# A graph attention layer and an FP4 feed-forward layer in one kernel: weight centring ahead of the edge tables, merges split up, bf16 blanks, and products of zeros in four pauses of TensorE

## The chip, the cores and the metric

The kernel runs on one core of a Trainium2 chip. The metric is device time in microseconds (us) from launch to end. TensorE (PE) multiplies matrices into eight PSUM banks, VectorE (DVE) and ScalarE (ACT) work element by element, GpSimd (POOL) issues the indirect gathers and a few powers, SyncE (SP) issues all other DMAs. Each engine runs its own instructions in the order in which they are written, and waits on semaphores that other engines raise.

## The reference, cut to what matters

```python
ms = mean(x**2); x = x * rsqrt(ms + EPS) * rms_w; x = x @ W_down       # x: layer-normed, 1250 x 1024 -> 256
xl, xr = (x @ Wl), (x @ Wr)                                            # 4 heads of 64
msg = xl[src] + xr[dst]                                                # 20,000 edges, sorted by dst, and self loops
e = einsum(where(msg > 0, msg, 0.2 * msg), att)
p = exp(e - segment_max(e, dst)[dst]);  alpha = p / segment_sum(p, dst)[dst]
x = x0 + segment_sum(alpha * xl[src], dst) @ W_up                      # first residual
xn = layernorm(x)                                                      # then the FP4 feed-forward layer:
h = silu(fp4(xn) @ fp4(w_gate).T) * (fp4(xn) @ fp4(w_up).T)            # blocks of 16 rounded to the FP4 grid
out = x + fp4(h) @ fp4(w_down).T                                       # second residual
```

## The kernel before

The 1250 nodes are ten blocks of 125, loaded in five chunks of 250. The work has four stages. All engines are written out by hand; nothing plans them.

**Start.** SP loads `w_down` and the RMS weights, then the edge lists (`src`, `dst`), `att`, and for each chunk c the columns `xT` (L385), once `Wl` (L387), and the rows `x` (L388, L389). DVE first builds tables from the edge lists: how many block ends each tile of 128 edges passes (L709 to L718), the tile of each step (L721, L723). Then it centres the down projection's weights: `column_sum` is their mean over the inputs, weighted by the RMS weight (L728 to L733); PE adds it up over the partitions (L1200, `sums_ready`), and DVE subtracts it (L737, `wd_ready`), so that the product of raw x with these weights is that of x minus its mean. Then come the segment tables (L741 to L754, `tables_ready`), the sums of `Wl` with `att` (L760, L762, `line_ready`), and `norm_of(c)`, which needs the rows of chunk c: statistics (L769, L770), a power on POOL, and a Newton step (L775 to L778, `r_ready`). `ends_ready` says that the first and last segments of each pair row stand in `carry` (L860 to L862); PE shifts them (L1246), and DVE builds the gates for the later scans (L867 to L890).

PE computes `hidden_rows(c)` (L1218: h of a chunk, two halves of eight products) and `left_rows(c)` (L1229: xl of two blocks); ACT copies h out (`h_out`) and scales xl by the row norm (`xl_out`). SP stores xl in a table in HBM; when all of it is stored, POOL starts.

**Gathers and scores.** POOL gathers the xl rows of 166 steps of 128 edges (L460), in order, each waiting only for the landing of the gather four before it. PE, ACT and DVE score the steps two at a time, and DVE quantises the feed-forward weights in between.

**First joint.** PE transposes the scores (L1363), DVE runs segmented maxima by scans (L989, L990), PE turns the runs' ends (L1372, L1375, L1376; `runs_turned`), DVE merges them (L1003 to L1009; `max_ready` at L1012), PE turns the maxima back (L1381), DVE subtracts (L1016), ACT exponentiates. PE clears six PSUM banks by products of zeros, "blanks": banks 3 to 5 by f32 zeros (L1389), banks 0 to 2 by bf16 zeros (L1395). Then PE sums weighed rows by block: `sum_rows` (L1403) needs `weighted_ready` from DVE's `weigh_source` (L1022, L1032), `sum_parts` (L1412) needs the denominators' bf16 parts.

**Second joint and feed-forward part.** `attend(n)` merges sums and self loops of two blocks on DVE (three operations, L1091, L1093, L1095; `attended_ready`). For a block b, `turn_attended` (PE) and `attended_out` (ACT) transpose it, `project_up` (L1450) multiplies by W_up in two halves, `first_residual` (L1102) adds x, `half_statistics` (L1106), `variance` and `normaliser` (with a power on POOL) give the norm, ACT's `normalise` (L633) applies it, `quantise_x` (L792 to L805, with ACT's `below_x`, L638, in the middle) rounds to FP4. PE turns that (`turn_xq`, L1459), ACT copies it (`xqT_out`), `gate_up` (L1470) multiplies, DVE's `hidden` quantises the product, `turn_hq` and `down` (L1490) give the second residual (L1142). In a loop over ten blocks these run staggered: DVE's turn b takes `quantise_x(b + 1)`, `first_residual(b + 3)`, `hidden(b)`, `second_residual(b - 1)`.

`UP_BANKS` says which PSUM banks `project_up` writes; blocks from 3 on use bank 4 for both halves, so that the second half waits until DVE has read the first.

## Time and profile before

| | |
|---|---|
| median of 3 runs | 650.23 us (649.03 to 651.11) |
| profiled execution | 649.34 us, span from first to last instruction 647.3 us |
| busy: PE, DVE | 549.0 us (85%), 511.4 us (79%) |
| busy: ACT, POOL | 217.8 us (34%), 184.3 us (28%) |
| mean granted clock of TensorE | 0.955 of 2.4 GHz |

Busy shares are means over stages with different limits; the table tells only that no engine is busy throughout. Times in the rows below are microseconds from the span's start. In a timeline, the bracket at the end of a row is the engine's idle time before it and what ended it. PEclk is the granted clock as a share of 2.4 GHz; it has two levels, 0.5 and 1.0.

### The profile page before, as it was taken

What the parts mean: (1) busy time and instruction counts of PE and PEld (TensorE: products, weight loads), DVE (VectorE), ACT (ScalarE), POOL (GpSimd) and SP (SyncE); (2) the same over time, 40 slices, a digit from 0 to 9 for tenths busy, and PEclk for the clock granted to TensorE, in tenths of its full rate; (3) what the DMA queues carried; (4) which work ended last, traced back from release to release, by engine and by line L of the source; (5) the groups of instructions that cost most, each with busy time, mean ns of one, the idle gap of its engine ahead of it and who ended that gap; (6) DMA issues with size and microseconds to landing.
All of it is one profiled execution on the core that took longest, in us unless ns stands there. A gap on an engine that the chain in (4) does not pass through costs nothing.

```text
span 647.3 us, 8655 instructions
## 1 busy us (share of the span) xinstructions
PE 549.0 (85%) x2264; PEld 386.9 (60%) x2265; DVE 511.4 (79%) x925; ACT 217.8 (34%) x533; POOL 184.3 (28%) x188
## 2 busy tenths in 40 slices
PE   1999788777788879996499999785699999999996
PEld 0788566655566657774268888633355555555552
DVE  4866859999988896565778888678989999999834
ACT  1011514444454445442265555212312222212210
POOL 0000477777777777772000000001000000000000
PEclk9999979999999989998589999986989999999999
DMA  9995435555455544331000069910001110111112
GB/s 237 231 213 131 115 100 150 160 155 148 140 168 153 141 110 119 107 106 49 1 0 0 0 146 241 284 59 0 0 1 32 33 32 1 32 32 33 32 33 63
DMA packets 33548, 61.28 MB, mean 95 GB/s; under 512 B 5103, under 2 KB 22124, under 8 KB 33522
## 3 DMA queue, kind: packets, MB, share of 16 engines
q1 hardware_dynamic: 25554, 38.85, 23.5%
q0 software_dynamic: 7968, 22.11, 12.7%
q8 instruction: 13, 0.21, 0.1%
q14 instruction: 13, 0.11, 0.1%
HBM read 50.20 MB, written 10.75 MB: 94 GB/s over the span
## 4 chain that ended last, share of the span: by engine, by line
PE 50%; POOL 25%; DVE 11%; issue 9%; DMA 3%; ACT 1%; SPq 1%; ACTq 0%; DVEq 0%; POOLq 0%
POOL arena L460 25%; PE psum L1403 13%; PE psum L1470 12%; PE psum L1490 8%; PE psum L1218 6%; PE psum L1450 5%; DMA arena<-xl_table,idx 2%; PE psum L1229 1%; PE psum L1459 1%; PE psum L1412 1%; PE psum L1389 1%; DVE arena L803 1%; DVE arena L804 1%; DVE arena L805 1%; DVE stats L1106 1%
## 5 line engine op out<-in xcount | busy, mean ns | idle before, releaser
L460 POOL DMA_INDIRECT arena<-xl_table,idx x166 | 173.5, 1045 | 61.4 <-issue 50.7
L1297 PE MATMUL psum<-xr_all,onehotT 125*128 x332 | 94.2, 407 | 38.7 <-ACT onehotT L530 28.0
L1470 PE MATMUL psum<-arena 128*125 128x352 f32 x320 | 99.0, 469 | 0.8 <-ACT arena L643 0.8
L1297 PEld LDWEIGHTS psum<-xr_all,onehotT 125*128 125x128 f32 x332 | 57.9, 194 | 60.0 <-issue 52.8
L1303 PE MATMUL psum<-arena,slide 128*128 (+1 forms) x332 | 89.0, 389 | 1.4 <-DMA arena<-xl_table,idx 1.4
L1403 PE MATMUL psum<-arena,scratch 128*125 (+1 forms) x332 | 88.5, 406 | 1.0 <-DVE arena L1032 1.0
L468 POOL TENSOR_TENSOR r_y<-r_a,r_half 125x1 f32<-125x1 f32 x10 | 6.6, 658 | 284.0 <-DVE r_a L1111 284.0
L1470 PEld LDWEIGHTS psum<-arena 128*125 128x125 f32 x320 | 61.4, 192 | 39.5 <-issue 8.0
L925 DVE SCALAR_TENSOR_TENSOR msg<-psum,att_row 128x512 f32<-128x512 f32 x83 | 56.4, 679 | 34.2 <-PE psum L1303 34.1
L1303 PEld LDWEIGHTS psum<-arena,slide 128*128 128x128 f32 x332 | 64.2, 194 | 13.1 <-DMA arena<-xl_table,idx 2.5
L1403 PEld LDWEIGHTS psum<-arena,scratch 128*125 128x125 f32 x332 | 57.1, 191 | 7.8 <-issue 2.1
L1032 DVE TENSOR_TENSOR arena<-arena,xr_all (+1 forms) x83 | 56.8, 688 | 0.5
L934 DVE TENSOR_REDUCE score<-msg 128x520 f32 (+1 forms) x83 | 56.5, 682 | 0.0
L539 ACT ACTIVATE msg<-psum 128x8 f32<-128x8 f32 x83 | 15.3, 184 | 121.2 <-DVE msg L925 121.1
L1490 PE MATMUL psum<-arena 128*125 128x512 f32 (+1 forms) x120 | 53.4, 594 | 1.3 <-ACT arena L659 1.3
L1450 PE MATMUL psum<-arena 128*125 128x512 f32 x80 | 40.6, 639 | 8.5 <-DVE arena L1102 5.8
L527 ACT ACTIVATE scratch<-psum,part_no 125x256 f32<-125x256 f32 x83 | 39.1, 472 | 1.8 <-issue 1.5
L1490 PEld LDWEIGHTS psum<-arena 128*125 128x125 f32 (+1 forms) x120 | 21.7, 187 | 26.0 <-issue 24.2
L1218 PE MATMUL psum<-arena 128*128 128x250 f32 x160 | 36.6, 388 | 0.0
L530 ACT ACTIVATE onehotT<-scratch 125x256 f32<-125x256 f32 x83 | 34.6, 417 | 2.6
L1218 PEld LDWEIGHTS psum<-arena 128*128 128x128 f32 x160 | 31.4, 198 | 4.2 <-issue 0.3
L638 ACT ACTIVATE arena<-arena 125x1024 f32<-125x1024 f32 x10 | 10.6, 1056 | 62.5 <-DVE arena L795 62.5
(223 smaller groups left out, 718.7 us busy)
## 6 DMA issues: line engine op xcount, KB each, us to landing
arena<-xT SPq DMA_DIRECT2D x5, 1000.0 KB, 22.0
arena<-x SPq DMA_DIRECT2D x5, 896.0 KB
arena<-x SPq DMA_DIRECT2D x1, 4480.0 KB
out<-arena SPq DMA_DIRECT2D x10, 448.0 KB
arena<-gu_table SPq DMA_DIRECT2D x1, 2816.0 KB, 38.0
arena<-xl_table,idx POOLq DMA_INDIRECT x166, 2.8
arena<-f_gu SPq DMA_DIRECT2D x5, 512.0 KB
gu_table<-arena SPq DMA_DIRECT2D x5, 512.0 KB, 3.9
```

The costliest lines, as they stand in the source:

```text
L460: nc.gpsimd.indirect_dma_start(out=gathered[:, s, :], out_offset=None, in_=xl_table[:, :], in_offset=bass.IndirectOffsetOnAxis(ap=idx[:, s ...
L527: nc.scalar.activation(apart[:, slot, :], bank[slot][0:BN, 0:2 * P], ACT.Abs, bias=part_no[0:BN, 0:1], scale=-1.0).then_inc(apart_ready, 1)
L925: nc.vector.scalar_tensor_tensor(per_head(slot)[:, :, 0:D].rearrange("p (u h) d -> p u h d", u=2), psum[:, 2 + 2 * slot:4 + 2 * slot, 0:HI ...
L934: nc.vector.tensor_reduce(group_at(score_all, i, g, 2 * H, SPAN), per_head(g % 2), AX.X, ALU.add).then_inc(att_done, 1)
L1032: nc.vector.tensor_tensor(rows, rows, part(ext_all, EXT).rearrange("p (u e) -> p u e", u=2)[:, :, 0:H].unsqueeze(3).broadcast_to([P, 2, H, ...
L1218: last = mm(bank[c % 2][:, half * CH:(half + 1) * CH], wd_sb[:, k, half * P:half * P + P], xT_sb[:, k, c * CH:(c + 1) * CH], start=(k == 0 ...
L1297: mm(bank[2 + 2 * slot + u][:, 0:ROW], onehotT[:, slot, u, :], xr_all[0:BN, bass.ds(columns[u], ROW)], start=True, stop=False)
L1303: last = mm(bank[2 + 2 * slot + u][:, 0:ROW], ident, row_at(arena[:, :], at if i is None else i * (2 * SPAN * ROW * WORD) + at, ROW), star ...
L1403: mm(sums_all[:, bass.ds(columns[u], HID)], wide_onehot[:, slot, u, :], step_part(i, g, u, arena[:, :], ROW)[:, 0:HID], start=False, stop= ...
L1450: last = mm(bank[UP_BANKS[b][half]][0:BN, :], attendedT[:, b, c, :], wu_sb[:, c, half * 512:half * 512 + 512], start=(c == 0), stop=(c == 1))
L1470: last = mm(bank[5 + half][0:BN, 0:INTER], xqT[:, k, :], gu_sb[:, k, half * INTER:(half + 1) * INTER], start=(k == 0), stop=(k == KC - 1))
L1490: last = mm(bank[DOWN_BANKS[half]][0:BN, :], hqT[0:QCOLS[k], k, :], dn_sb[0:QCOLS[k], k, half * 512:half * 512 + 512], start=(k == 0), sto ...
```

## The change

*Weight centring first.* DVE centres the weights before it waits for the edge lists, and SP issues the columns of chunk 0 before the edge lists. From chunk 1 on, SP issues the columns of a chunk before the rows of the chunk ahead of it. PE runs one half of `hidden_rows(0)` before it adds up the tiles, and chunks 0, 1 and 2 before it turns the segment tables. DVE's table steps stand between `norm_of(0)`, `norm_of(1)` and `norm_of(2)`, and `ends_ready` comes behind `norm_of(2)`; ACT's order follows.

*Merges.* `attend` is split into `add_self`, `add_sums` and `divide_sums`; `attend(2)` moves ahead of the first residual, the pieces of `attend(3)` stand between other operations, `attend(4)` comes behind `quantise_x(1)`. ACT's `below_x(0)` goes ahead of `attended_out(3)` and `(4)`. `project_up(3)` writes banks 3 and 0.

*Blanks.* Banks 3 to 5 are cleared with bf16 zeros too.

*Zeros.* `stay_awake(n, times)` multiplies one row of bf16 zeros by 512 columns of zeros into bank n, which nobody reads: 20 times at the start, 16 behind the turned runs, 12 ahead of `turn_attended(0)`, 10 ahead of `turn_xq(0)`.

```diff
-UP_BANKS = ((5, 0), (6, 1), (5, 0)) + ((4, 4),) * (NB - 3)
+UP_BANKS = ((5, 0), (6, 1), (5, 0), (3, 0)) + ((4, 4),) * (NB - 4)
...
 # SP
             sp.dma_start(rms_sb[:, :], rms).then_inc(params_in, 16)
...
+            load_columns(0)
             sp.wait_ge(edges_blank, 1)
...
-            for c in range(CHUNKS):
-                nodes, two = slice(c * CH, (c + 1) * CH), slice(2 * c, 2 * c + 2)
-                sp.dma_start(xT_sb[:, :, nodes], xTv[:, :, nodes]).then_inc(xT_in[c], 16)
-                if c == 0:
-                    sp.dma_start(wl_sb[:, :, 0:HID], lrv[:, :, 0:HID]).then_inc(wl_in, 16)
-                sp.dma_start(x_rows[0:SPLIT, two], xv[0:SPLIT, two]).then_inc(x_in[c], 16)
-                sp.dma_start(x_rows[SPLIT:BN, two], xv[SPLIT:BN, two]).then_inc(x_in[c], 16)
+            sp.dma_start(wl_sb[:, :, 0:HID], lrv[:, :, 0:HID]).then_inc(wl_in, 16)
+            for c in range(1, CHUNKS):
+                load_columns(c)
+                load_rows(c - 1)
+            load_rows(CHUNKS - 1)
...
 # ACT
             h_out(0)
+            h_out(1)
+            xl_out(0)
+            h_out(2)
             act.wait_ge(seg_turned, 1)
...
-            for c in range(1, CHUNKS):
+            xl_out(1)
+            for c in range(3, CHUNKS):
...
-            for b in range(2, 5):
-                attended_out(b)
+            attended_out(2)
             below_x(0)
+            attended_out(3)
+            attended_out(4)
...
 # DVE: the start, in its new order (the same operations as before)
+            dve.wait_ge(params_in, 32)      # column_sum, column_ready
+            dve.wait_ge(edges_in, 16 * 6)   # edge_f, thresholds
+            dve.wait_ge(sums_ready, 1)      # wd_sb centred, wd_ready
             for g in range(2):              # tiles passed, passed_ready
...
             norm_of(0)
+            dve.wait_ge(tile_no_ready, 1)   # tile_no, chosen
+            norm_of(1)
+            dve.wait_ge(chosen_ready, 2)    # segment tables, tables_ready
+            norm_of(2)
             dve.wait_ge(seg_copied, 1)      # same_l, carry, ends_ready
...
-            norm_of(1)
             dve.wait_ge(ends_turned, 1)
...
-            for c in range(2, CHUNKS):
+            for c in range(3, CHUNKS):
                 norm_of(c)
...
 # DVE: second joint
             attend(1)
+            attend(2)
             dve.wait_ge(x_back, 32)
             first_residual(0, 0)
             half_statistics(0, 0)
+            add_self(3)
             first_residual(0, 1)
             half_statistics(0, 1)
             variance(0)
-            attend(2)
+            add_sums(3)
             normaliser(0)
...
             variance(1)
-            attend(3)
+            divide_sums(3)
+            half_statistics(2, 0)
             normaliser(1)
-            half_statistics(2, 0)
             half_statistics(2, 1)
             variance(2)
+            quantise_x(1)
+            normaliser(2)
             attend(4)
-            normaliser(2)
             for b in range(NB):
-                if b + 1 < NB:
+                if b and b + 1 < NB:
                     quantise_x(b + 1)
...
 # PE
+            zeros_bf = zeros[0:1, 0:256].bitcast(mybir.dt.bfloat16)
+            def stay_awake(n, times):
+                for _ in range(times):
+                    mm(bank[n][:, :], zeros_bf[:, 0:P], zeros_bf, start=True, stop=True)
+            pe.wait_ge(zeros_done, 1)
+            stay_awake(6, 20)
...
+            hidden_half(0, 0)
+            pe.wait_ge(passed_ready, 1)     # tiles added up, tile_no_ready
+            hidden_half(0, 1)
+            hidden_rows(1)
             pe.wait_ge(chosen_ready, 2)     # step_edges_ready
...
-            hidden_rows(0)
+            pe.wait_ge(line_ready, 1)
+            left_rows(0)
+            hidden_rows(2)
             pe.wait_ge(tables_ready, 1)     # four transposes, seg_turned
...
-            hidden_rows(1)
-            pe.wait_ge(line_ready, 1)
-            left_rows(0)
+            left_rows(1)
             pe.wait_ge(ends_ready, 1)       # two products, ends_turned
...
-            for c in range(2, CHUNKS):
-                hidden_rows(c)
-                left_rows(c - 1)
+            hidden_rows(3)
+            left_rows(2)
+            hidden_rows(4)
+            left_rows(3)
             left_rows(CHUNKS - 1)
...
             nc.tensor.transpose(bank[5][0:PAIRS, H:2 * H], run_r[:, 1:PAIRS + 1], ident[0:H, 0:H]).then_inc(runs_turned, 1)
+            stay_awake(7, 16)
             pe.wait_ge(max_ready, 1)
...
             for n in (3, 4, 5):
-                mm(bank[n][:, :], zeros[0:1, 0:P], zeros[0:1, :], start=True, stop=True)
+                mm(bank[n][:, :], zeros_bf[:, 0:P], zeros_bf, start=True, stop=True)
...
             pe.wait_ge(wu_in, 16)
+            stay_awake(6, 12)
             turn_attended(0)
...
             pe.wait_ge(attended_ready, 3)
+            stay_awake(1, 10)
             turn_xq(0)
...
                 if b == 0:
-                    pe.wait_ge(attended_ready, 5)
+                    pe.wait_ge(attended_ready, 4)
                     project_up(3, 0)
+                    pe.wait_ge(x1_ready, 6)
+                    project_up(3, 1)
                 else:
                     turn_hq(b - 1)
-                if b + 3 < NB:
+                if b and b + 3 < NB:
                     pe.wait_ge(x1_ready, 2 * (b + 3) + 1)
                     project_up(b + 3, 1)
...
                     if b == 1:
-                        pe.wait_ge(x1_ready, 6)
+                        pe.wait_ge(x1_ready, 8)
                     down(b - 1)
                 if b + 4 < NB:
-                    pe.wait_ge(x1_ready, 2 * (b + 3) + 2)
+                    if b == 0:
+                        pe.wait_ge(attended_ready, 5)
+                    else:
+                        pe.wait_ge(x1_ready, 2 * (b + 3) + 2)
                     project_up(b + 4, 0)
```

Where a whole block of operations only moves, the diff above shows its wait, and names behind a `#` what stands in it.

## Rows read from the trace of the kernel before

**Rows 1.** Chain that ended last, by time: start, duration, what; start and gathers.
```profile
48.28 6.75 PE psum L1218 x32
...
71.54 1.18 POOL arena L460
```

**Rows 2.** Columns of chunks 2 and 3: issue on SP's queue, time to landing.
```profile
L385 SPq DMA_DIRECT2D arena<-xT x1: 409/409/409, 11.9 to 11.9; - x1
...
DMA to landing us min/median/max: 22.2/22.2/22.2
...
L385 SPq DMA_DIRECT2D arena<-xT x1: 397/397/397, 21.7 to 21.7; - x1
...
DMA to landing us min/median/max: 22.9/22.9/22.9
```

**Rows 3.** VectorE's timeline in the start: start, duration, line, idle before.
```profile
21.79 0.33 DVE L741 TENSOR_TENSOR seg<-count_row,scratch 128x166 f32<-128x166 f32 x1
...
24.96 0.25 DVE L754 TENSOR_SCALAR scratch<-scratch 128x166 f32<-128x166 f32 x1
...
31.64 0.41 DVE L860 TENSOR_TENSOR xr_all<-xr_all 83x255 f32<-83x255 f32 x1
...
32.15 0.14 DVE L862 COPY carry<-xr_all 83x1 f32<-83x1 f32 x1
...
49.29 1.42 DVE L769 BATCH_NORM_STATS2 stats<-arena 125x6 f32<-125x512 f32 x2 [1.26 <-DMA arena<-x]
...
54.26 0.16 DVE L778 TENSOR_TENSOR r_y<-r_y,r_t 125x2 f32<-125x2 f32 x1
```

**Rows 4.** TensorE's timeline in the two joints.
```profile
317.85 1.37 PE L1381 MATMUL psum<-slide,xr_all 83*128 83x83 f32 x8 [5.35 <-DVE wait_taker L1012]
319.15 5.49 PE L1389 MATMUL psum<-zeros 1*128 1x512 f32 x6
324.43 1.48 PE L1395 MATMUL psum<-zeros 1*128 1x512 bf16 x3
325.84 5.36 PE L1403 MATMUL psum<-arena,scratch 128*125 128x256 f32 x16
...
420.71 0.41 PE L1443 MATMUL psum<-slide,arena 125*128 125x125 f32 x2 [4.50 <-DVE arena L1095]
...
463.56 1.98 PE L1450 MATMUL psum<-arena 128*125 128x512 f32 x4 [2.77 <-DVE arena L1102]
...
469.65 3.41 PE L1450 MATMUL psum<-arena 128*125 128x512 f32 x4 [3.04 <-DVE arena L1102]
```

**Rows 5.** Stretches: length, busy PE, PEld, DVE, ACT, POOL, PEclk, DMA share, GB/s.
```profile
325.00:329.00 4.00, 4.00 (x11) 2.46 (x10) 3.48 (x6) 3.71 (x10) 0.00 (x0) 0.50 0.00 0
329.00:331.00 2.00, 2.00 (x10) 1.73 (x9) 0.00 (x0) 0.14 (x1) 0.00 (x0) 0.95 0.00 0
...
446.70:452.00 5.30, 5.30 (x9) 3.13 (x10) 5.02 (x14) 1.24 (x1) 1.75 (x2) 0.50 0.00 0
...
470.00:474.00 4.00, 4.00 (x8) 1.84 (x8) 3.10 (x10) 0.00 (x0) 0.54 (x1) 0.68 0.02 4
...
473.06:492.51 19.45, 19.45 (x66) 11.04 (x66) 17.59 (x34) 4.79 (x9) 0.54 (x1) 1.00 0.00 0
```

**Rows 6.** VectorE's timeline in the two joints.
```profile
327.81 0.67 DVE L1032 TENSOR_TENSOR arena<-arena,xr_all 128x512 f32<-128x512 f32 x1
...
425.24 0.69 DVE L1102 TENSOR_TENSOR arena<-arena,psum 125x512 f32<-125x512 f32 x1 [2.63 <-PE psum L1450]
...
439.42 0.69 DVE L802 TENSOR_SCALAR arena<-arena 125x1024 int32<-125x1024 int32 x1 [1.87 <-ACT arena L638]
...
453.77 1.22 DVE L792 TENSOR_REDUCE q_max<-arena 125x64 f32<-125x1024 f32 x1
...
462.82 0.68 DVE L1102 TENSOR_TENSOR arena<-arena,psum 125x512 f32<-125x512 f32 x1
...
472.12 1.22 DVE L792 TENSOR_REDUCE q_max<-arena 125x64 f32<-125x1024 f32 x1
```

More of the change, by code:

```diff
@@ L1200, in _, with hidden_half @@
             mm(bank[5][:, 0:HID], ones[:, :], column_sum, start=True, stop=True).then_inc(sums_ready, 1)
-            pe.wait_ge(chosen_ready, 2)
-            for t in range(2):
-                at = bank[7][:, (t + 1) * STEPS:(t + 2) * STEPS]
-                mm(at, edge_f[:, t, 0, :], chosen[:, 0, :], start=True, stop=False)
-                last = mm(at, edge_f[0:TILES - P, t, 1, :], chosen[0:TILES - P, 1, :], start=False, stop=True)
-            last.then_inc(step_edges_ready, 1)
-            def hidden_rows(c):
+            def hidden_half(c, half):
                 pe.wait_ge(xT_in[c], 16)
@@ L1213, in hidden_rows @@
                     pe.wait_ge(h_copied, c - 1)
-                for half in range(2):
-                    for k in range(KC):
-                        if c == half == 0:
-                            pe.wait_ge(wd_ready, k + 1)
-                        last = mm(bank[c % 2][:, half * CH:(half + 1) * CH], wd_sb[:, k, half * P:half * P + P],
-                                  xT_sb[:, k, c * CH:(c + 1) * CH], start=(k == 0), stop=(k == KC - 1))
-                last.then_inc(h_ready, 1)
+                for k in range(KC):
+                    if c == half == 0:
+                        pe.wait_ge(wd_ready, k + 1)
+                    last = mm(bank[c % 2][:, half * CH:(half + 1) * CH], wd_sb[:, k, half * P:half * P + P],
+                              xT_sb[:, k, c * CH:(c + 1) * CH], start=(k == 0), stop=(k == KC - 1))
+                if half:
+                    last.then_inc(h_ready, 1)
+            def hidden_rows(c):
+                hidden_half(c, 0)
+                hidden_half(c, 1)
             def left_rows(c):
@@ L1231, in left_rows @@
                     last.then_inc(xl_made, 1)
-            hidden_rows(0)
+            hidden_half(0, 0)
+            pe.wait_ge(passed_ready, 1)
+            mm(bank[7][:, 0:STEPS], ones[:, :], passed[:, 0, :], start=True, stop=False)
+            mm(bank[7][:, 0:STEPS], ones[0:TILES - P, :], passed[0:TILES - P, 1, :], start=False, stop=True).then_inc(tile_no_ready, 1)
+            hidden_half(0, 1)
+            hidden_rows(1)
+            pe.wait_ge(chosen_ready, 2)
+            for t in range(2):
+                at = bank[7][:, (t + 1) * STEPS:(t + 2) * STEPS]
+                mm(at, edge_f[:, t, 0, :], chosen[:, 0, :], start=True, stop=False)
+                last = mm(at, edge_f[0:TILES - P, t, 1, :], chosen[0:TILES - P, 1, :], start=False, stop=True)
+            last.then_inc(step_edges_ready, 1)
+            pe.wait_ge(line_ready, 1)
+            left_rows(0)
+            hidden_rows(2)
             pe.wait_ge(tables_ready, 1)
```

85 lines of the change are left out of this document (46 added, 39 removed).

## The prediction, made before the changed kernel ran

> **What bounds the kernel now.** I read the chain that ended last in order of time first, to see which engine sets the pace when. TensorE runs the five chunks of the first projection back to back (the fourth starts at 48.28); when the last table row is stored, GpSimd's gathers start at 71.54 [rows 1], and from there each has only the gather before it ahead of it, to the last. So what the start wins or loses reaches the end of the gathers whole. Then come two joints where engines hand over to each other, at 302 to 332 (segment maxima, start of the sums) and 416 to 473 (end of the sums, start of the feed-forward part), and between and behind them TensorE alone: a feed-forward block has a period of 19.45, TensorE busy 19.45 of it, VectorE 17.59 [rows 5]. Next I read the loads and VectorE's timeline in the start [rows 2, 3], then TensorE's pauses with the granted clock around them [rows 4, 5], last VectorE in the joints [rows 6]. The change is worth what it does in these three stretches; I sum them.
>
> **Start: loads.** The columns of chunk 2 were issued at 11.9 and landed 22.2 later, at 34.1; those of chunk 3 at 21.7 + 22.9 = 44.6 [rows 2]. The rows of chunk 3, issued just behind, landed at 49.29, where VectorE had waited 1.26 for them [rows 3]. So loads land in the order of issue, a chunk in about 5 us. The change issues columns one chunk ahead of rows. The bytes ahead of the rows of chunk 1 are then those that were ahead of the columns of chunk 2, so they land at 34.1; those of chunk 2 at 44.6. Nothing is added or taken from the queue.
>
> **Start: VectorE.** Centring moves to the front, and the segment tables go between the row norms. That puts two late loads ahead of what TensorE waits for. One norm_of takes 49.29 to 54.42, 5.13; the table steps L741 to L754 take 21.79 to 25.21, 3.42; L860 to L862 take 0.65 [rows 3]. So norm_of(1) ends at 34.1 + 5.13 = 39.2, tables_ready comes at 42.65, norm_of(2) waits for its rows until 44.6 and ends at 49.75, ends_ready comes at 50.4.
>
> **Start: TensorE.** It gets to the transposes early (I reckon some 40: centring is done by 17, three chunks take 7 each) and waits there till 42.65; four transposes and left_rows(1), some 2.2, take it to 45; then it stands before ends_ready for 5.4, and hidden_rows(3), left_rows(2) and all later table rows are queued behind that wait. hidden_rows(3) starts at 50.65 where it started at 48.28 [rows 1]: 2.4 later. The earlier centring thus buys a lead that the wait eats.
> The pause also costs clock. After a pause of 3.04 the products at 469.65 took 3.41 for four where the four at 463.56, after 2.77, took 1.98; the clock averaged 0.68 from 470 to 474 [rows 4, 5], half of 2.4 GHz for most of it. It came back 3.3 after the first full products at 325.84 (0.50 until 329, then 0.95), and in the longest case it was still 0.50 after 5.30 [rows 4, 5]. Half of that is lost: 1.6, at most 2.7. Start: 2.4 + 1.6 = **+4.0**. Bounds: +5.1; and -2.9 if the rows landed some 5 earlier, about as before (then tables_ready 37.6, ends_ready 45.2, no long pause). I take +4.0, since the rows of chunk 3 tie the landing to the order of issue.
>
> **First joint (312 to 332).** Removed: three f32 blanks, 5.49, for three bf16 ones at a third of 1.48 each: 4.0 less [rows 4]. Added: sixteen zero products between the end of the turned runs and L1381, a pause of 5.35 that ends at 317.85. What are they worth? The rows answer: the zero products from 319.15 to 325.9 kept TensorE busy for 6.7, yet the clock stood at 0.50 until 329, and rose 3.3 after the first products with 128 rows of data [rows 4, 5]. So I take zeros in one row as worth nothing to the clock. Then sixteen at 0.43 to 0.49 take 6.9 or more from 312.5: to 319.4, 1.5 past 317.85, and L1381 with all of VectorE behind it is 1.5 late. The last of the four weighed groups comes at 327.81 + 0.67 + 1.5 = 330.0 [rows 6], its four products take some 1.0 at full clock, so the sixteen end at 331.0; before, they ended at 325.84 + 5.36 = 331.2. The 4.0 that the blanks free is idle time before that group. Sum: **0**; +0.8 if the clock rises only behind the last group, -2.2 if the zeros do raise it (L1381 0.6 shorter, last group at 327.8, and 1.0).
> The Trainium skill says in "TensorE: Matmul & The Clock Gate", Part 1 (The HAM clock gate), that the engine's clock follows how busy it has lately been, and names no condition on the data. By that the sixteen would bring the clock up and the joint would be -2.2; the zeros in this trace speak against it.
>
> **The other zeros.** Twenty at the start end near 11, before anything else can run. Twelve lie in the pause of 4.50 before 420.71 [rows 4] and take 2.6 at full clock, since real products end just before; ten lie in the pause before turn_xq(0), which waits for quantise_x(0) till 441.6. Each is hidden by VectorE's work; run at half clock, twelve would take 5.2, 0.7 beyond their cover.
>
> **Second joint (416 to 492).** attend(2), three operations of 0.7, goes into the 2.63 that VectorE waits before 425.24 [rows 6]: 2.1 less later. Two thirds of attend(3) go in front of normaliser(0): 0.45 back at first_residual(0, 1), the rest into the wait for GpSimd's power; normaliser(0) comes 0.4 earlier. below_x(0) ahead of two attended_out takes the 1.87 before 439.42 [rows 6] away. quantise_x(0) ends 2.3 earlier. attend(4), 2.1, and quantise_x(1) only change places, so VectorE's next block starts with the waits saved: first_residual(3, 0) at 459.9 for 462.82, 2.9 earlier, and quantise_x(2) at 469.2 for 472.12 [rows 6]. The banks of block 3 let TensorE finish project_up(3) without VectorE, so gate_up(1) starts at about 465 for 473.06 (469.65 + 3.41). But that 8 isn't the gain: project_up(4, 1) waits for first_residual(4, 0), 9.05 after quantise_x(2) starts (453.77 to 462.82 [rows 6]) and 0.7 long: 478.95. TensorE ends gate_up(1) and turn_hq(0) at 474.9 and stands 4.05, with turn_xq, down(0) and gate_up(2) queued behind. From there project_up, turn_xq and turn_attended, down, project_up (1.75 + 1.05 + 0.4 + 5.2 + 1.7) lead to gate_up(2) at 489.0, for 492.5: 3.5 earlier. With the pause longer than the 3.04 of [rows 4], four products take 3.41 again, 1.7 more: 490.75. Sum: **-1.8**; bounds -4.0 (clock held in both pauses) and -0.8 (clock back only after down(0)'s first half). From gate_up(2) on TensorE is busy in all of each period, so this is kept.
>
> **Sum.** 4.0 + 0 - 1.8 = +2.2. The profiled execution took 649.34 (span 647.3, 2.0 around it), so its like would take 651.5; it lies 0.9 under the median 650.23 of the runs, so the median should be **652.4**. A measurement of this kernel can tell some 0.3%, 1.95 us, from no change.
>
> **Rivals.**
> *The rows land in time (the other side).* If two loads in the queue share the engines rather than follow each other, the rows of chunks 1 and 2 land as early as before, ends_ready comes at 45.2 and the start gives -2.9: -4.7 in all, 645.5. For: 22 us from issue to landing means many loads in flight. Against: rows 4.7 after columns at 44.6 and 49.29. The sum turns to faster by 0.3% where hidden_rows(3) starts at full clock before 48.1.
> *The zeros do hold the clock*: first joint -2.2, second 0.5 better as project_up(0) runs at full clock; start as forecast, for no zeros stand in its pause. -0.5: 649.7. For: six of the nine blanks that left the clock low were f32, and the new ones are bf16. Against: the three bf16 ones raised nothing either. This is the way that the skill's page, above, would have it.
> *The clock survives both new pauses*: start +2.4, second joint -3.5: -1.1, 649.1. For: 2.77 was survived; against: 3.04 was not, and these are 5.4 and 4.05.
> *All pauses cost their bound*: +5.1, +0.8, -1.8: +4.1, 654.3.
>
> **Chances.** Forecast 0.42, which with 1.2 either way lies 0.25 over the +1.95 and 0.17 under it. Rows in time 0.15, all faster. Zeros hold 0.15: 0.12 same, 0.03 faster. Clock survives 0.16: 0.12 same, 0.04 faster. Bounds 0.12, slower. Together faster 0.22, same 0.41, slower 0.37. The range takes in all but the first rival's middle and the far ends: 646.5 to 655; the forecast's own is 651.2 to 653.6.
>
> **What would show it.** Right: VectorE waits for rows before the third norm_of, TensorE stands some 5 us before the fourth chunk and runs its first products at half clock, the first gather starts near 75.5; L1381 comes 7 us after the turned runs; the first products on summed rows end where they ended, counted from the last score; gate_up(2) comes 1.8 earlier, counted from the end of the sums. Wrong: rows landing near 39 for chunk 2, a clock of 1.00 right behind a row of zeros, or gate_up(2) more than 4 earlier.

## The result, and the profile after

The changed kernel takes 644.74 us (median of 7 runs, 641.51 to 646.21) for 650.23: ratio 0.992 with a 95% interval of 0.990 to 0.994, **0.8% faster**. I had forecast 652.4, with a range of 646.5 to 655. Its profiled execution took 644.27, span 642.3. The rival "the rows land in time" had given 645.5; that this lies so near is in part luck, for the start won 2.0 more than its 2.9 and the first joint lost 1.5 where it had nothing.

Milestones, start times from TensorE's and GpSimd's timelines (for the two "end" rows and the last, the end):

| | before | after |
|---|---|---|
| fourth chunk, `hidden_rows(3)` | 48.11 | 43.87 |
| first gather | 71.54 | 66.64 |
| last score, end | 302.21 | 297.25 |
| sixteen first sums, end | 331.20 | 327.71 |
| `gate_up(0)` | 446.70 | 441.06 |
| `gate_up(1)` | 472.89 | 461.17 |
| `gate_up(2)` | 492.35 | 487.38 |
| last instruction | 647.27 | 642.30 |

So the start won 4.2 at the fourth chunk and 4.9 at the first gather, where I had forecast a loss of 4.0; the first joint gave back 1.5 (forecast 0); the second won 1.9, counted from the end of the sums (forecast 1.8).

The start in the chain that ended last of the changed kernel, in order of time (answers to [rows 1]):

```profile
42.03 1.75 PE psum L1261 x8
43.78 0.08 PE psum L1290 x2
43.86 0.15 PE psum L1291 x2
44.01 6.86 PE psum L1245 x32
...
66.64 1.88 POOL arena L469
```

No pause stands before the fourth chunk (L1245 at 44.01): TensorE works through. The loads say why. The columns of chunks 2 and 3 on SP's queue, with the time to landing (answers to [rows 2]):

```profile
L377 SPq DMA_DIRECT2D arena<-xT x1: 398/398/398, 8.9 to 8.9; - x1
...
DMA to landing us min/median/max: 12.2/12.2/12.2
...
L377 SPq DMA_DIRECT2D arena<-xT x1: 398/398/398, 13.2 to 13.2; - x1
...
DMA to landing us min/median/max: 17.0/17.0/17.0
```

And VectorE's timeline, where the second and third norm_of begin:

```profile
25.70 0.69 DVE L761 BATCH_NORM_STATS2 stats<-arena 125x6 f32<-125x512 f32 x1 [0.25 <-DMA arena<-x]
...
35.55 0.69 DVE L761 BATCH_NORM_STATS2 stats<-arena 125x6 f32<-125x512 f32 x1
```

Columns of chunk 2 land at 21.1 and of chunk 3 at 30.2. The rows of chunk 1 are there at 25.70, after a wait of 0.25, where I had them at 34.1; for the rows of chunk 2 VectorE doesn't wait at all.

TensorE in the two joints of the changed kernel (answers to [rows 4]):

```profile
306.90 6.98 PE L1226 MATMUL psum<-zeros 1*128 1x512 bf16 x16
313.81 1.37 PE L1427 MATMUL psum<-slide,xr_all 83*128 83x83 f32 x8
315.11 1.46 PE L1435 MATMUL psum<-zeros 1*128 1x512 bf16 x3
318.04 1.43 PE L1440 MATMUL psum<-zeros 1*128 1x512 bf16 x3 [1.47 <-issue]
319.40 2.07 PE L1448 MATMUL psum<-arena,scratch 128*125 128x256 f32 x4
323.31 4.41 PE L1448 MATMUL psum<-arena,scratch 128*125 128x256 f32 x12 [1.83 <-ACT scratch L628]
...
413.03 3.18 PE L1226 MATMUL psum<-zeros 1*128 1x512 bf16 x12
417.51 0.68 PE L1488 MATMUL psum<-slide,arena 125*128 125x125 f32 x2 [1.30 <-DVE arena L1117]
418.66 5.37 PE L1495 MATMUL psum<-arena 128*125 128x512 f32 x8 [0.47 <-ACT arena L641]
...
475.23 3.77 PE L1495 MATMUL psum<-arena 128*125 128x512 f32 x4 [4.01 <-DVE arena L1129]
```

And the granted clock there, in stretches (length, then busy time of PE, PEld, DVE, ACT, POOL, then PEclk, DMA share and GB/s; answers to [rows 5]):

```profile
310.00:314.00 4.00, 4.00 (x11) 1.21 (x9) 2.23 (x7) 0.93 (x1) 0.00 (x0) 0.50 0.00 0
...
322.00:326.00 4.00, 2.69 (x6) 2.14 (x7) 2.44 (x5) 2.83 (x9) 0.00 (x0) 0.50 0.00 0
326.00:328.00 2.00, 2.00 (x15) 1.70 (x13) 0.08 (x1) 0.06 (x1) 0.00 (x0) 0.88 0.00 0
...
413.00:416.00 3.00, 3.00 (x15) 1.05 (x13) 2.59 (x9) 0.00 (x0) 0.00 (x0) 0.87 1.03 398
...
418.00:422.00 4.00, 3.53 (x5) 1.49 (x5) 3.42 (x6) 0.38 (x1) 0.00 (x0) 0.50 0.73 242
...
475.00:479.00 4.00, 3.77 (x5) 1.57 (x6) 3.75 (x10) 0.50 (x1) 0.00 (x0) 0.50 0.00 0
```

Two things are to be seen. The zeros do nothing for the clock: TensorE is busy with them for all of 310 to 314, at 0.50. Under the twelve, which start at full clock, the clock falls although TensorE is never idle (mean 0.87 from 413 to 416); behind them, with a pause of only 1.30, the eight products of `project_up(0)` take 5.37, as they took 5.26 behind 4.50 of nothing. And the pause before the second half of `project_up(4)` is there as worked out, 4.01, with the four products behind it at half clock, 3.77.

### The profile page after: what moved, and what is told of

It is laid out like the page before. It is cut to its first block, busy times and chain, and to the rows that moved or that the text cites. A ratio compares the mean times of both kernels' runs of the same rounds, so it can differ in the third digit from the quotient of the medians.

```text
span 642.3 us, 8771 instructions
## 1 busy us (share of the span) xinstructions
PE 570.7 (89%) x2319; PEld 394.0 (61%) x2320; DVE 511.4 (80%) x925; ACT 218.1 (34%) x533; POOL 182.7 (28%) x188
## 4 chain that ended last, share of the span: by engine, by line
PE 50%; POOL 25%; DVE 11%; issue 9%; DMA 3%; ACT 1%; SPq 0%; ACTq 0%; DVEq 0%
POOL arena L469 25%; PE psum L1448 13%; PE psum L1515 10%; PE psum L1535 8%; PE psum L1245 6%; PE psum L1495 5%; PE psum L1226 2%; DMA arena<-xl_table,idx 2%; PE psum L1261 1%; PE psum L1504 1%; PE psum L1457 1%; DVE arena L812 1%; DVE arena L820 1%; DVE arena L821 1%; DVE arena L822 1%
## 5 line engine op out<-in xcount | busy, mean ns | idle before, releaser
L1348 PE MATMUL psum<-arena,slide 128*128 (+1 forms) x332 | 90.8, 396 | 0.8 <-DMA arena<-xl_table,idx 0.8
L1048 DVE TENSOR_TENSOR arena<-arena,xr_all (+1 forms) x83 | 56.8, 688 | 0.5
L540 ACT ACTIVATE scratch<-psum,part_no 125x256 f32<-125x256 f32 x83 | 39.1, 472 | 1.7 <-issue 1.5
L1245 PE MATMUL psum<-arena 128*128 128x250 f32 x160 | 37.5, 395 | 0.7 <-DVE arena L737 0.7
L1245 PEld LDWEIGHTS psum<-arena 128*128 128x128 f32 x160 | 31.9, 201 | 5.8 <-issue 1.6
L1038 DVE TENSOR_TENSOR scratch<-count_row,rel 128x250 f32<-128x250 f32 x42 | 17.6, 420 | 18.4 <-PE psum L1457 17.8
```

The costliest lines, as they stand in the source:

```text
L540: nc.scalar.activation(apart[:, slot, :], bank[slot][0:BN, 0:2 * P], ACT.Abs, bias=part_no[0:BN, 0:1], scale=-1.0).then_inc(apart_ready, 1)
L1048: nc.vector.tensor_tensor(rows, rows, part(ext_all, EXT).rearrange("p (u e) -> p u e", u=2)[:, :, 0:H].unsqueeze(3).broadcast_to([P, 2, H, ...
L1245: last = mm(bank[c % 2][:, half * CH:(half + 1) * CH], wd_sb[:, k, half * P:half * P + P], xT_sb[:, k, c * CH:(c + 1) * CH], start=(k == 0 ...
L1348: last = mm(bank[2 + 2 * slot + u][:, 0:ROW], ident, row_at(arena[:, :], at if i is None else i * (2 * SPAN * ROW * WORD) + at, ROW), star ...
```

## The experiments

The theory after the result: the rows of chunk 1 land 8.4 us sooner than I had them, so TensorE's own work sets the start. Three rivals for why: the new order of loads makes loading faster; the trace that I read was of an execution that loaded slowly; or my chain from late rows to TensorE was wrong and late rows cost nothing. For the joints: one-row zeros against taller ones, and each edit alone.

All runs together. "Joint 1" is from the last score to the end of the sixteen first sums, "joint 2" from the end of the sums to `gate_up(2)`, both and the fourth chunk's start from the timelines. "Five ahead" is the landing of the load with wd, Wl and five chunks of rows or columns ahead of or in it: the columns of chunk 2 where the pairs stand as before (issue plus time to landing), the rows of chunk 1 where columns go ahead, shown only where VectorE waited for them (the start of its norm_of).

| run | five ahead | fourth chunk | joint 1 | joint 2 | us, or ratio to before (95%) |
|---|---|---|---|---|---|
| before | 34.1 | 48.11 | 28.99 | 76.21 | |
| before_2 | 27.0 | 47.98 | 28.44 | 76.08 | 649.36 |
| before_3 | 30.6 | 48.71 | 29.75 | 77.17 | 650.46 |
| before_4 | 32.7 | 48.25 | 29.27 | 76.49 | 650.06 |
| second_joint | 32.1 | 47.70 | 28.47 | 73.30 | 0.996 (0.994 to 0.998) |
| short_blanks | 26.8 | 48.10 | 30.14 | 76.86 | 1.002 (1.001 to 1.004) |
| old_order | 26.3 | 43.12 | 31.01 | 74.36 | 0.995 (0.993 to 0.997) |
| old_order_2 | 28.4 | 42.87 | 30.59 | 74.37 | 642.54 |
| old_order_3 | 31.5 | 43.29 | 31.61 | 75.54 | 646.22 |
| columns_first | 25.6 | 42.62 | 31.65 | 75.41 | 644.59 |
| columns_ahead | 29.7 | 46.06 | 31.17 | 74.50 | 651.78 |
| order_only | no wait | 50.75 | 28.85 | 76.54 | 1.006 (1.004 to 1.008) |
| after | 25.7 | 43.87 | 30.47 | 74.35 | 0.992 (0.990 to 0.994) |
| after_2 | 25.8 | 43.11 | 31.62 | 74.90 | 646.07 |
| no_zeros | 25.6 | 43.52 | 29.52 | 74.84 | 0.992 (0.989 to 0.995) |
| tall_zeros | 26.0 | 41.66 | 29.75 | 74.36 | 0.985 (0.981 to 0.990) |
| tall_ones | 26.6 | 41.68 | 30.15 | 71.66 | 638.83 |
| warm | no wait | 43.46 | 28.44 | 72.08 | 0.981 (0.977 to 0.986) |
| warm_joints | 26.0 | 41.84 | 28.28 | 72.09 | 0.980 (0.978 to 0.982) |
| rows_late | (32.35) | 46.93 | 30.61 | 74.42 | 1.000 (0.998 to 1.002) |

(In rows_late seven chunks stand ahead of those rows or in them, see 3.)

**1. The kernel before, traced again (before_2, before_3, before_4).** No edit.

> The kernel before, unchanged, profiled once more. Its first trace moved 5.65 MB of loads in the first 24 us; the changed kernel, with the new order, 6.69 MB; the changed kernel with the old order, 6.21 MB. If the rate of the first trace is what the kernel before does each time: 5.5 to 5.8 MB again, columns of chunk 3 landing at 44 to 46. If the first trace was a slow one among executions that differ: 6.0 to 6.4 MB, columns of chunk 3 at 36 to 41. The time is 648 to 651 either way.

> The kernel before, a third trace. Fourteen traces moved 252 to 268 GB/s over the first 48 us but for two, 227 and 241, and these two are among the four with the start and the order of loads of the kernel before. If slow loading belongs to that start: about half of such traces under 245. If it is chance that comes to any kernel: one trace in seven. 648 to 651 either way.

> As before_3: under 245 GB/s about every second time if slow loading belongs to the start of the kernel before, one time in seven if it is chance. 648 to 651.

The columns of chunks 2 and 3 in before_2:

```profile
L385 SPq DMA_DIRECT2D arena<-xT x1: 514/514/514, 10.7 to 10.7; - x1
...
DMA to landing us min/median/max: 16.3/16.3/16.3
...
L385 SPq DMA_DIRECT2D arena<-xT x1: 397/397/397, 19.0 to 19.0; - x1
...
DMA to landing us min/median/max: 17.4/17.4/17.4
```

They land at 27.0 and 36.4, for 34.1 and 44.6 in [rows 2], and VectorE's wait of 1.26 in [rows 3] is gone. The span is 647.3 in both. Over the first 48 us the four traces moved 227, 259, 248 and 241 GB/s. So one program loads at different rates in different executions; in the kernel before nothing hangs on it, so its time doesn't tell. The trace that I had read is the slowest of the nine with this order of loads: their columns of chunk 2 land from 26.3 to 34.1. The question of the last traces, whether slow loading belongs to the kernel's old start or comes to any kernel by chance, stays open: of before_3, before_4 and the two further traces of old_order below (249 and 246) one is under 245.

Rate is only half of it. The profile lists 6.6 MB for the loads up to and with the columns of chunk 2 (`w_down`, the RMS weights, the edge lists, `att`, `Wl` and five pieces of 1.02 MB). By their landing 7.8 MB had moved in before (230 GB/s over 34.1 us) and 7.0 in before_2 (258 over 27.0): 1.2 and 0.4 MB of loads queued behind had moved as well. So loads in the queue overlap, as the rival in the prediction supposed, and a landing is not set by the bytes ahead alone. Estimated from these figures, about 3 of the 7.1 us between the two traces are rate and about 4 the loads from behind. In all nine old traces the surplus is 0.4 to 0.6 MB where the columns land by 28.4, and 1.1 to 1.3 MB where they land from 30.6 on.

**2. The order of loads.** The new lines of the change, alone on the kernel before (order_only) and taken back from the changed kernel (old_order, three traces); then the changed kernel with only one half of them: the first columns ahead of the edge lists (columns_first), or columns one chunk ahead of rows behind the edge lists (columns_ahead).

The added lines:

```diff
+            load_columns(0)
             sp.wait_ge(edges_blank, 1)
...
+            for c in range(1, CHUNKS):
+                load_columns(c)
+                load_rows(c - 1)
+            load_rows(CHUNKS - 1)
```

> The kernel before with the new order of loads and nothing else. Theory O (the order itself makes loads land sooner): columns of chunk 3 land near 30, as in the changed kernel, for 44.6 before. The time does not fall, since TensorE had no pause between 17.39 and the last chunk that a load ended, and the edge list now stands behind 256 KB of columns, which I estimate at 1 to 3 us for all that follows: 650 to 653. Theory V (the loading rate differs for a reason outside the order: another execution, or what the engines write meanwhile): columns of chunk 3 land at 43 to 46 as before, and the time is the same 650 to 653.

> The changed kernel with the old order of loads. Theory O: columns land near 11, 22, 34, 45 and 55 as in the kernel before; TensorE would want those of chunks 3 and 4 at 43.9 and some 51, so it waits there, the first gather starts 2 to 4 us later than 66.64, and the time is 646.5 to 649. Theory V: columns of chunk 3 land near 30, as in the changed kernel, and the time is 644 to 646.

> The changed kernel with the old order of loads, a second trace. If the old order makes slow loading likely: under 245 GB/s about every second time, rows of chunk 1 after 28, VectorE waiting for them and the time 646 to 649. If it takes the old start of the engines too, or is rare chance: 250 to 260, no waits, 643 to 647.

> As old_order_2, a third trace: under 245 GB/s and 646 to 649 if the old order makes slow loading likely, 250 to 260 and 643 to 647 if not.

> The changed kernel with the first columns still ahead of the edge lists, but rows and columns in pairs as in the old order behind them. Nine traces of the old order moved 236 to 259 GB/s in the first 24 us, eight of the new one 277 to 279. If the place of the edge lists makes the difference: 274 to 282. If it is the columns going one chunk ahead of the rows: 235 to 260. 642 to 647 either way.

> The changed kernel with the edge lists first, as in the old order, and behind them the columns one chunk ahead of the rows, as in the new. If the place of the edge lists makes the difference: 235 to 260 GB/s in the first 24 us. If it is the columns going ahead: 274 to 282. Since the rows of chunk 1 then have a chunk of columns more ahead of them, a slow execution would make VectorE wait for them to 28 or more and TensorE start the fourth chunk later than 44; 642 to 648.

Alone, the new order makes the kernel 0.6% slower: the edge lists land later, the first chunk starts at 24.34 for 21.64. (The expectation has 256 KB of columns ahead of the edge lists; the profile lists 1000 KB.) Taken back, it costs the start nothing: the fourth chunk starts at 42.9 to 43.3, even where the columns of chunk 2 land at 31.5, since in the old order the rows of chunk 1 come before them. The intervals of the two ratios, 0.995 and 0.992, overlap, so the time can't tell them apart. My expectation of 2 to 4 us lost there rested on the slow-loading trace and fell with it. What the start won comes from its other edits, the centring moved first and the operations regrouped around it; which of these is worth what was not tested.

But the new order does change the landing. With all of it the rows of chunk 1 are there at 25.6 to 26.6 in all six traces that show it; of nine old ones the fastest, at 26.3, is as early. Columns first alone: 25.6. Columns ahead alone: 29.7, and there the forecast's pause comes true; VectorE and TensorE in columns_ahead:

```profile
29.69 1.42 DVE L761 BATCH_NORM_STATS2 stats<-arena 125x6 f32<-125x512 f32 x2 [3.12 <-DMA arena<-x]
```
```profile
45.74 0.31 PE L1290 MATMUL psum<-carry,slide 83*83 83x1 f32 x2 [3.34 <-DVE carry L879]
45.91 0.29 PE L1291 MATMUL psum<-carry,slide 83*83 83x1 f32 x2
46.06 8.68 PE L1245 MATMUL psum<-arena 128*128 128x250 f32 x32
```

TensorE stands 3.34, and the chunk behind, 8.68 for 6.99, runs part of its time at half clock. The first gather comes at 70.58, 3.9 behind the changed kernel's. The execution takes 651.78; 2.8 more of that were lost among the gathers, which I can't explain. By one execution each it is the first line, the columns ahead of the edge lists, that brings the rows in time: in columns_first 0.4 MB from behind had moved by the landing, as in the changed kernel, in columns_ahead 1.2 MB. The rates of the first 24 us don't separate the halves as I had expected (271 and 269 GB/s, old 236 to 259, new 277 to 279).

**3. Rows made late (rows_late).** The changed kernel with other lines for the loads:

```diff
-            for c in range(1, CHUNKS):
-                load_columns(c)
-                load_rows(c - 1)
-            load_rows(CHUNKS - 1)
+            for c in range(1, 4):
+                load_columns(c)
+            load_rows(0)
+            load_columns(4)
+            for c in range(1, CHUNKS):
+                load_rows(c)
```

> The changed kernel with the columns of chunks 0 to 3 ahead of the first rows, so that the rows of chunk 1 come with 1 MB more ahead of them, those of chunk 2 with as much ahead as in the changed kernel plus half of one. It asks whether the chain of the forecast (late rows, segment tables behind them, TensorE before the slid ends) holds once rows are late. If it does: rows of chunk 1 land near 33, the tables are ready near 41, the ends near 47, the fourth chunk starts at 47 to 48 for 43.9, and with a clock restart the time is 3.4 to 5 above the changed kernel: 648 to 650. If rows of that lateness cost nothing (the tables have slack): 644 to 646.

(The expectation counts 1 MB more ahead of the rows of chunk 1; it is two pieces, 2 MB.)

VectorE's wait for the rows of chunk 1, and TensorE before the fourth chunk:

```profile
32.35 0.69 DVE L763 BATCH_NORM_STATS2 stats<-arena 125x6 f32<-125x512 f32 x1 [2.13 <-DMA arena<-x]
```
```profile
46.61 0.31 PE L1292 MATMUL psum<-carry,slide 83*83 83x1 f32 x2 [3.31 <-DVE carry L881]
46.78 0.29 PE L1293 MATMUL psum<-carry,slide 83*83 83x1 f32 x2
46.93 8.68 PE L1247 MATMUL psum<-arena 128*128 128x250 f32 x32
```

The chain of the forecast, fed with 32.35, gives 32.35 + 5.13 + 3.42 = 40.90 for the tables (the third norm_of began at 40.85), then 5.13 and 0.65 to 46.7 for the ends: TensorE's products on them stand at 46.61, behind a pause of 3.31. The chunk behind takes 8.68 where the fifth of the changed kernel takes 6.91, so the clock costs 1.8 (I had taken 1.6). The first gather comes at 71.62, 5.0 behind the changed kernel's, and the whole gain is gone: 649.88, ratio 1.000. The chain was right; only its input was not.

**4. The zeros taken out, and made tall (no_zeros, tall_zeros, tall_ones).** The first drops the four `stay_awake` calls. The others:

```diff
-        zeros = sb("zeros", [1, 512])
+        zeros = sb("zeros", [P, 512])
...
-                    mm(bank[n][:, :], zeros_bf[:, 0:P], zeros_bf, start=True, stop=True)
+                    mm(bank[n][:, :], warm[:, 0:P], warm, start=True, stop=True)
```

`warm` is the second half of `zeros`, 128 rows of 512 bf16 columns; in tall_ones it holds numbers near 1.

> The changed kernel without its 58 added zero products (the nine blanks stay). Theory Z0 (products of one row of zeros do nothing for the clock): same start, the reset of the segment maxima 1.4 us sooner after the turned runs, second joint unchanged: 643.0 to 644. Theory Z1 (they hold the clock): products behind the pauses go from half of them slow to all of them slow, 1 to 3 us lost: 645.5 to 648.

> The changed kernel with the 58 added zero products made 128 rows high instead of one; number and columns stay. Theory R (the height of the product is what the clock looks at): clock up during the twenty at the start, so the first chunk's first half takes 4 us in place of 6.33; up during the sixteen (they take some 5.2 in place of 6.98), and the products behind the last weighed groups run at full speed; after the twelve the first project_up takes 3.7 in place of 5.4; in all 3 to 5 us less, 640 to 642. Theory D (zeros count for nothing at any height): as the changed kernel, 644 to 646.

> The added products 128 rows high, as in the run with tall zeros, but with every element near 1 in place of 0. If only height counts: the same clock (up some 5 us after the first product, up again within the sixteen), the same milestones within 1 us and 637 to 642. If data counts too: clock up sooner or held longer, the first project_up of the second joint at full speed (3.7 in place of 5.4), 1 to 3 us less.

Without zeros the reset of the segment maxima comes 5.63 after the turned runs, as before, for 7.05, and joint 1 is 0.9 shorter than in the changed kernel's first trace; joint 2 at 74.84 lies within the 74.35 to 74.90 of after and after_2. The time's ratio, 0.992 in both, can't tell the two apart.

Tall zeros are another matter, in TensorE's timeline of tall_zeros:

```profile
2.15 6.23 PE L1229 MATMUL psum<-zeros 128*128 128x512 bf16 x20 [2.15 <-DVE zeros L711]
...
304.01 6.32 PE L1229 MATMUL psum<-zeros 128*128 128x512 bf16 x16
310.17 0.74 PE L1430 MATMUL psum<-slide,xr_all 83*128 83x83 f32 x8
310.84 0.82 PE L1438 MATMUL psum<-zeros 1*128 1x512 bf16 x3
314.03 1.43 PE L1443 MATMUL psum<-zeros 1*128 1x512 bf16 x3 [2.38 <-issue]
315.39 2.07 PE L1451 MATMUL psum<-arena,scratch 128*125 128x256 f32 x4
```

Twenty take 6.23 for 8.71 with one row, and the eight transposes behind the sixteen 0.74 for 1.37: full clock, with the same number of products, the same columns, the same zeros, and only the height changed. The three blanks behind run at 0.82; then comes a pause of 2.38, and the next three are at half clock again. tall_ones does the same (6.74 for the twenty, 0.74 for the transposes, 5.40 for 5.39 at `project_up(0)`): the data doesn't matter here. Only 1 and 128 rows were tried, nothing between.

The expectation gave 1 to 3 us less if data counted, and joint 2 of tall_ones is 2.7 shorter. That comes from elsewhere. In both kernels a pause of 2.9 stands before `gate_up(1)`. In tall_zeros the clock lives through it and `gate_up(1)` takes 9.73; in tall_ones it falls (0.50 from 458 to 462) and `gate_up(1)` takes 12.66, which fills the next pause, before the second half of `project_up(4)`, down to 1.07 for 4.01:

```profile
457.19 9.73 PE L1518 MATMUL psum<-arena 128*125 128x352 f32 x32 [2.90 <-ACT arena L656]
471.25 3.77 PE L1498 MATMUL psum<-arena 128*125 128x512 f32 x4 [4.01 <-DVE arena L1130]
```
```profile
458.17 12.66 PE L1518 MATMUL psum<-arena 128*125 128x352 f32 x32 [2.89 <-ACT arena L656]
472.23 1.98 PE L1498 MATMUL psum<-arena 128*125 128x512 f32 x4 [1.07 <-DVE arena L1130]
```

The four products then take 1.98 for 3.77. A slower `gate_up(1)` was the cheaper one, and whether the clock falls in a pause of 2.9 differed from one execution to the other.

**5. The edits of the joints alone (short_blanks, second_joint).** The first is the kernel before with the first three blanks in bf16, the second the kernel before with the edits of the second joint and no zeros.

```diff
             for n in (3, 4, 5):
-                mm(bank[n][:, :], zeros[0:1, 0:P], zeros[0:1, :], start=True, stop=True)
+                mm(bank[n][:, :], zeros_bf[:, 0:P], zeros_bf, start=True, stop=True)
```

> The kernel before with only the first three blanks in bf16. If the 4 us taken out are all idle time before the last weighed group and the clock comes back as before: the sixteen first sums end where they ended, 649.5 to 650.5. If the sums that then start early run in pieces, so that the clock comes back later than with one unbroken run of products: 0.5 to 1.5 more, 650.5 to 652. If the joint was short of TensorE time: 1 to 2 less.

> The kernel before with only the edits of the second joint (banks of block 3, attend(2) and the parts of attend(3) moved, below_x(0) ahead of two copies, attend(4) behind quantise_x(1)), without any added zeros. The forecast's term stands alone here: gate_up(1) some 8 earlier, a pause of 4 before the second half of project_up(4), gate_up(2) 1.8 earlier, counted from the end of the sums; 648.2 to 648.7 if the pause costs the clock, 646.5 to 647 if it does not, 650 or more if the gathered lead is lost wholly in the pause.

The shorter blanks make the kernel 0.2% slower. TensorE in that run:

```profile
326.27 2.07 PE L1403 MATMUL psum<-arena,scratch 128*125 128x256 f32 x4
330.20 5.47 PE L1403 MATMUL psum<-arena,scratch 128*125 128x256 f32 x12 [1.86 <-ACT scratch L615]
```

Counted from the last score the sums start 2.9 earlier, stop for 1.86 until ACT has made the matrix of the second group (`scratch`, L615, behind its copies for the denominators), and the twelve that are left take 5.47, nearly all at half clock; with the long blanks all sixteen had run unbroken, in 5.36 [rows 4]. The traced execution is the slowest of its ten (654.56, median 651.04), but of the 5.2 that it lies above the trace of before, 3.3 were lost before the last score, outside the joint.

The second joint alone gives 0.42% (0.22 to 0.62), some 2.7 us, and 2.9 in the trace. This is the second case of its expectation, 646.5 to 647. The pause of 4.01 is there too, but the four products behind it took 2.55, part of them at full clock, for 3.77 in the changed kernel. So the term lay between 1.8 and 2.9, by how long the clock stayed down behind that pause.

**6. Pauses filled with tall zeros (warm, warm_joints).** Tall products as in 4, the six blanks tall too, and more of them: 14 and 12 before the sums, 8 and 4 between the first weighed groups, 20, 17 and 17 in the second joint's pauses. The two differ at the start alone, 36 and 3 products against 26. The line for the last of these pauses:

```diff
+                if b == 1:
+                    stay_awake(1, 17)
                 if b and b + 3 < NB:
                     pe.wait_ge(x1_ready, 2 * (b + 3) + 1)
                     project_up(b + 3, 1)
```

> Tall zeros, and enough of them to fill the pauses: 36 and 3 at the start, 14 and 12 before the sums, the six blanks tall too, 8 and 4 between the first weighed groups, 20 and 17 in the second joint's first two pauses, 17 in the pause of 4.01 before the second half of project_up(4). If the clock follows tall products whatever their data: at full speed the first chunk's first half (1.3 less than with tall zeros alone), the first sums (some 2), project_up(0) (1.6, of which VectorE's path lets through perhaps a half), project_up(4, 1) and what follows (2): 4 to 6 us under the run with tall zeros, 635 to 637. If the clock needs real products near by: 639 to 642, as with tall zeros alone.

> The run with filled pauses, with 26 tall products at the start in place of 36 and 3, since with 36 the first chunk began 14.89 for 12.68 with 20. If that was the queue of zeros ahead of real work: first chunk at 12.6 to 13.2, fourth at 41.5 to 42, 636 to 637.5. If the later start came from the loads: as with 36 and 3, 638 to 639.

TensorE in warm_joints:

```profile
314.80 1.12 PE L1452 MATMUL psum<-arena,scratch 128*125 128x256 f32 x4
...
319.31 1.12 PE L1452 MATMUL psum<-arena,scratch 128*125 128x256 f32 x4 [1.67 <-ACT scratch L628]
...
408.28 4.26 PE L1229 MATMUL psum<-zeros 128*128 128x512 bf16 x19
412.63 0.44 PE L1494 MATMUL psum<-slide,arena 125*128 125x125 f32 x2
413.53 3.70 PE L1501 MATMUL psum<-arena 128*125 128x512 f32 x8 [0.47 <-ACT arena L641]
...
467.12 3.61 PE L1229 MATMUL psum<-zeros 128*128 128x512 bf16 x16
470.57 1.88 PE L1501 MATMUL psum<-arena 128*125 128x512 f32 x4
```

The four first sums take 1.12 for 2.07, the eight of `project_up(0)` 3.70 for 5.37, the four of `project_up(4)` 1.88 for 3.77. Joint 1 is 28.28; the best of the kernel before was 28.44, so full pauses bring that joint back to where the long blanks had it. With 36 and 3 products at the start the first chunk began at 14.89, with 26 at 12.80: zeros queued ahead of real work. So warm, at 638.7, missed the 635 to 637 expected of it, and warm_joints, at 636.68, met its 636 to 637.5; it takes 2.0% less than the kernel before and is the best of these kernels.

## Why the prediction was wrong

**The step that failed** is the landing of the rows: "The bytes ahead of the rows of chunk 1 are then those that were ahead of the columns of chunk 2, so they land at 34.1; those of chunk 2 at 44.6". Two things were wrong in it. The 34.1 is one slow-loading execution's; the nine old traces have a median of 30.6. And the landing isn't set by the bytes ahead alone: 0.4 to 1.3 MB queued behind had moved by then (experiment 1). "Nothing is added or taken from the queue", I wrote, yet with the first columns ahead of the edge lists the same bytes are there by 25.6 to 26.6 each time. Fed with 25.70, the forecast's own sum is: norm_of(1) ends at 30.8, the tables at 34.3 (measured 35.5, behind TensorE's products on the edges), norm_of(2) at 40.7, the ends at 41.3, before TensorE wants them at 43.6. (Measured 43.2, since they also wait for ACT's copy of the turned tables, which this sum leaves out; still in time.) No pause; TensorE's own work sets the start and wins 4.2, 4.9 at the first gather. Fed with the median 30.6 it would have been 35.7, 39.1, then, with the rows of chunk 2 not before 40.5 (columns of chunk 3 in before_3), 45.6 and 46.3: a fourth chunk at 46.5, 1.6 sooner than before, as columns_ahead with 29.7 has it at 46.06; the clock behind such a pause (1.7 there) would have taken that back. The rival that came true I had given 0.15; its reason, loads that share the engines, has the overlap in the bytes for it, but that this made the rows early isn't shown.

**Start, VectorE and TensorE** behind late rows: right, tables, ends, pause and clock restart alike, once rows were late (experiment 3).

**First joint**: forecast 0, at most +0.8. The eight runs with both edits (after, after_2, the three old_order, rows_late, columns_first, columns_ahead) have 31.09 on average, the six with neither (the four of before, order_only, second_joint) 28.96: +2.1. The sixteen zeros delay the reset by 1.42 (forecast 1.5) and are worth nothing to the clock, as forecast. What failed is that the last four products would run "at full clock" and that the 4.0 freed by the blanks was idle time before the last weighed group. That group came even 0.6 sooner than forecast (L1048 ends at 324.43), but the sixteen ended 3.3 behind it for 1.0: the sums had stopped for 1.83 for ACT's matrix of the second group, which the forecast does not have, and sums in two pieces get the clock back later (0.50 until 326 in the stretches above). By short_blanks that alone costs 1.2 (30.14 for 28.96), by no_zeros 0.6; these are one trace each, and the six spread from 28.44 to 29.75, so the size is rough.

**The other zeros**: right; they cost nothing and hold nothing. The twelve took 3.18 for the 2.6 forecast, since the clock fell under them. The Trainium skill ("TensorE: Matmul & The Clock Gate", Part 1) ties the clock to how busy the engine has been and names no condition on what it multiplies. The runs agree as to data (zeros and ones alike) and differ as to height: one row kept TensorE busy from 310 to 314 at 0.50, 128 rows in tall_zeros had it at full speed by the sixteenth product. Here the measurement decides.

**Second joint**: forecast -1.8. The same eight and no_zeros average 74.74, the four of before and order_only 76.50: -1.8. The pause, 4.01, was forecast as 4.05, its price as 1.7 (3.77 against the 1.88 of warm_joints is 1.9). The four took 3.77 or 3.78 in all nine traces; only second_joint, with 2.55, paid less.

**The sum**: -4.9 at the first gather, about 0 through the gathers, +1.5 in the first joint of this trace, +0.4 in the sums, -1.9 in the second joint, together -4.9; the spans differ by 5.0. The medians differ by 5.5. The 0.4 in the sums I can't explain; the medians' further 0.5 lies within their intervals.

**Open**: why the old order loads at rates from 227 to 259 GB/s (first 48 us) in executions of the same program, why more or less of the loads behind moves early, and by what the first columns ahead of the edge lists help; that they do rests on one execution for each half.

## What to carry to other kernels

A time to landing read from one trace is that of one execution: where nothing waits on a load, equal times say nothing of it, so before a change makes something hang on it, take more traces or carry the spread as bounds, and don't carry a landing over to another order of the queue by bytes alone. When products are to keep TensorE's clock up, give them all 128 rows and enough of them to reach the next real product: the same 58 products gained nothing with one row (ratio 0.992 with and without), with 128 rows 0.7% (0.985), and filled pauses 1.2% (0.980). Shortening work ahead of a wait can cost: three shorter blanks let the sums start before ACT was ready, so that they ran in pieces, and the clock came back later.

## What the runs showed of the hardware that was not expected

- Height (1 or 128 rows), not data, decided whether a product of zeros raised TensorE's clock: sixteen of one row in 6.98 with 1.37 for the eight transposes behind, of 128 rows 6.32 and 0.74.
- One program's columns of chunk 2 landed between 27.0 and 34.1 in four executions that ended within 0.2% of each other; with the first columns ahead of the edge lists the same bytes were there by 25.6 to 26.6 in seven. By such a landing 0.4 to 1.3 MB of loads queued behind it had moved.
- After twelve tall products and a pause of 1.81 the eight of `project_up(0)` still took 5.39 in tall_zeros; with twenty and no pause to speak of 3.70. The clock was still 1.00 in the pause and fell behind it, with the eight under way (0.65 from 415 to 416, 0.50 to 418).
- A pause of 2.9 kept the clock in tall_zeros (32 products behind it in 9.73) and lost it in tall_ones (12.66).
